# Attention: the first value product of a unit is issued ahead of the transposes of the rotated query

**Trace summary.** One profiled execution on the slowest core, in us unless ns is written; L12 is line 12 of the kernel. 1 busy time (PEld: TensorE's weight loads), 2 busy tenths in 40 slices (PEclk: granted clock), 3 DMA queues, 4 the chain that ended last, 5 costly groups with the idle time before them and its releaser, 6 DMA issues.

```text
span 899.9 us, 13237 instructions
## 1 busy us (share of the span) xinstructions
PE 761.4 (85%) x4153; PEld 609.9 (68%) x4156; DVE 656.9 (73%) x1297; ACT 391.9 (44%) x783; POOL 427.7 (48%) x420
## 2 busy tenths in 40 slices
PE   2606537599989999899989888889999999999995
PEld 2503323477766877677767777667888888888884
DVE  3896943667786768866696776587877877877876
ACT  1203323366755666656755655532222223323321
POOL 3064103455793667845594556421443443443440
PEclk9856868799999999999999999989999999999998
DMA  7313000000000000000000000000111111111101
GB/s 261 141 47 93 1 12 12 1 1 1 1 1 12 0 0 0 0 12 0 0 0 11 25 0 1 18 24 31 45 43 52 44 43 52 43 44 52 40 30 47
DMA packets 15468, 27.98 MB, mean 31 GB/s; under 512 B 1552, under 2 KB 8272, under 8 KB 15184
## 3 DMA queue, kind: packets, MB, share of 16 engines
q1 hardware_dynamic: 13904, 27.07, 9.1%
q10 hardware_dynamic: 1536, 0.56, 0.2%
HBM read 26.58 MB, written 1.05 MB: 31 GB/s over the span
## 4 chain that ended last, share of the span: by engine, by line
PE 65%; DVE 22%; issue 4%; ACT 4%; DMA 2%; SPq 1%; POOL 1%; DVEq 0%; ACTq 0%
PE ps L697 17%; PE ps L699 17%; PE ps L698 17%; PE ps L895 3%; PE ps L907 3%; PE ps L965 3%; DVE nmx L1295 3%; DVE paT_lo L1207 2%; PE ps L941 2%; DMA w2f<-in_w2T 1%; DVE qf L1372 1%; ACT qraw L638 1%; ACT qsq L642 1%; DVE XN L1089 1%; DVE big L1153 1%
## 5 line engine op out<-in xcount | busy, mean ns | idle before, releaser
L477 POOL TENSOR_TENSOR W_hi<-kst,numbers 128x768 fp32r<-128x768 f32 x34 | 50.1, 1474 | 157.3 <-PE ps L699 157.3
L454 POOL TENSOR_TENSOR pa<-pa,rin 128x384 f32<-128x384 f32 (+1 forms) x64 | 62.5, 977 | 130.2 <-DVE rin L1313 130.1
L1468 DVE SCALAR_TENSOR_TENSOR Y<-ps,c,Y 128x256 f32<-128x256 f32 x264 | 114.6, 476 | 0.6 <-PE ps L699 0.6
L697 PE MATMUL ps<-lnT_hi,W_hi 128*128 128x512 f32 x272 | 108.3, 398 | 0.0
L699 PE MATMUL ps<-lnT_hi,W_lo 128*128 128x512 f32 x272 | 107.6, 396 | 0.0
L698 PE MATMUL ps<-lnT_lo,W_hi 128*128 128x512 f32 x272 | 107.6, 395 | 0.0
L660 ACT ACTIVATE hT<-ps 128x512 f32<-128x512 f32 x68 | 40.7, 598 | 143.6 <-PE ps L699 143.6
L561 ACT ACTIVATE pa<-ps,nbq,qsc 128x384 f32<-128x384 f32 (+1 forms) x128 | 91.9, 729 | 8.9 <-DVE nbq L1302 8.9
L555 ACT ACTIVATE paT_hi<-ps 128x512 fp32r<-128x512 f32 x112 | 62.6, 596 | 68.0 <-PE ps L965 67.9
L1239 DVE TENSOR_TENSOR aT<-hT,ps 128x512 f32<-128x512 f32 x68 | 46.9, 689 | 61.4 <-ACT hT L660 61.4
L1207 DVE TENSOR_TENSOR paT_lo<-ps,paT_hi 128x512 fp32r<-128x512 f32 x112 | 73.4, 681 | 19.1 <-ACT paT_hi L555 19.1
(11 more groups left out here) (230 smaller groups left out, 1992.1 us busy)
## 6 DMA issues: line engine op xcount, KB each, us to landing
kst<-in_experts SPq DMA_DIRECT2D x34, 384.0 KB, 2.9
stag<-in_wq SPq DMA_DIRECT2D x2, 1024.0 KB, 8.5
stag<-in_wo SPq DMA_DIRECT2D x2, 1024.0 KB, 5.5
X<-in_x SPq DMA_DIRECT2D x4, 256.0 KB, 4.7
ctxT<-in_ctxT_in SPq DMA_DIRECT2D x1, 1024.0 KB, 12.2
ctx_sb<-in_ctx_in SPq DMA_DIRECT2D x1, 1024.0 KB, 15.1
ctB<-in_ctxT_in SPq DMA_DIRECT2D x4, 256.0 KB, 2.6
out_dram<-X SPq DMA_DIRECT2D x1, 1024.0 KB, 4.5
```

The costliest lines, as they stand in the source:

```text
L454: nc.gpsimd.tensor_tensor(pa[:, s, i, 0:n], pa[:, s, i, 0:n], rin[:, s, i:i + 1].to_broadcast([P, n]), ALU.mult).then_inc(pn_done, 1)
L477: link(nc.gpsimd.tensor_tensor(parts[0][:, to, :], W[:, e, :], numbers[:, 0:1].to_broadcast([P, EW]), ALU.mult), w_hi, x + 1)
L697: mm(out, lhs[0], rhs[0], start=start, stop=False)
L1468: nc.vector.scalar_tensor_tensor(out=Y[:, t, :], in0=src, scalar=c[:, t, bass.ds(e, 1)], in1=Y[:, t, :], op0=ALU.mult, op1=ALU.add).then_i ...
```

**Starting point.**

- time, median of 3 runs: 898.96 us (898.67 to 902.02)
- the profiled execution: 901.7 us, span 899.9 us
- PE busy over the span: 761.4 us (85%)
- VectorE busy: 656.9 us (73%)
- ScalarE busy: 391.9 us (44%)
- GpSimd busy: 427.7 us (48%)
- PE busy between 300 and 400 us (attention): 94.39 us, granted clock 1.00
- VectorE busy between 300 and 400 us: 75.20 us
- chain that ended last, by engine: PE 65%, DVE 22%, issue 4%, ACT 4%
- eviction of one bank by ScalarE (128x512, high part), mean: 596 ns
- low part by VectorE (128x512), mean: 681 ns

**Computes.**

```python
B, L, T = 4, 256, 256            # as called here: batch, queries, context tokens
q = rms_norm((x @ wq).reshape(B, L, 16, 128), q_norm_w)
k = rms_norm((x @ wk).reshape(B, L, 4, 128), k_norm_w)
v = (x @ wv).reshape(B, L, 4, 128)
k_ctx = rms_norm((ctx @ wk_ctx).reshape(B, T, 4, 128), k_norm_w)
v_ctx = (ctx @ wv_ctx).reshape(B, T, 4, 128)
q = q * cos + rotate_half(q) * sin
k = k * cos + rotate_half(k) * sin
scores = einsum('blhd,bmhd->bhlm', q, concat([k_ctx, k])) / sqrt(128) + causal mask
out = einsum('bhlm,bmhd->blhd', softmax(scores), concat([v_ctx, v]))
x = x + gate * (out.reshape(B, L, 2048) @ wo)
```

**Modification.** The first value product of a unit (key tile 0: three matmuls of 128x512) is issued on TensorE ahead of the four transposes of the rotated query of unit `j+2`. The other value products stay behind them. Nothing else moves, on no other engine, and all waits of each call go with it: the product's wait for `x3_done` (the addition into X) and for the low part of the transposed probabilities now stands ahead of the wait for `qf_done`.

```diff
                         pe.wait_ge(gate_exp, 1)
                         pe.wait_ge(tp_lo, norm_index(2) + 1)
                         gate(6, 4 * P, 2 * P)
+                    if old:
+                        values(j, 0)
                     if s2:
                         turn_query(j + 2)
                     if old:
-                        for k in range(keys(j)):
+                        for k in range(1, keys(j)):
                             values(j, k)
                     if j == UB - 2 and old and new:
                         turn_keys(0, 2)
```

**Estimate beforehand.** It took TensorE as nearly always the limit, except where VectorE finishes late. Losses of 4.7 us (units 0 and 5, last batch) less 1.5 gained made about 3 us slower: 902.0 us, between 898.3 and 905.8.

**Effect.** The kernel now needs 1.0% more time.

The changed kernel took 909.33 us (median of 6 runs, 908.27 to 911.27) beside 900.11 us (898.5 to 902.02, 6 runs) for the kernel before on the same chip: a ratio of 1.0103, 95% interval 1.0083 to 1.0124. It is about 9 us slower. The profiled execution took 911.27 us, with a span of 909.5 us.

The account below looks back on a forecast made before the run.

Parts of the forecast that it names:

- the waits that respond: On TensorE: the key tile's bank eviction wait, 1.5 us in six cases, and the wait for qf, 14.3 us in ten.
- the sign: Whole kernel: about 3 us slower; chances 0.06 faster by over 0.5%, 0.66 within 0.5%, 0.28 slower.
- the gap for qf: TensorE's 14.3 us wait before the transposes: looks fillable, but VectorE adds into X after qf and the product waits for X.
- the wait for the key tile: Wait for a key tile's eviction from the same bank, 0.3 us at most each: the product fills it, gaining 1 to 1.5 us.
- Unit 5: Product and transposes both stand behind X, so QT_lo on VectorE's chain comes some 0.9 us later; charged three times.
- Unit 6: It waits for qf too, but VectorE's chain of key work comes later and hides it; no loss charged.
- the last batch at 0.4 us: Last batch: a loss of 0.4 us, besides the 0.4 us charged for its unit 0.
- TensorE as the limit wherever the change acts: Attention stretches: TensorE nearly always the limit, 94 to 96% busy; the chain leaves it only where VectorE finishes late.
- unit 0 at 0.4 us: qf released the transposes at 396.34 and X ended at 396.68: a loss of 0.4 us, charged four times.
- unit 7 at nothing: The prediction's sum of losses has no term for unit 7.
- 3.9 for units 0 and 5: First three batches: losses of 0.4 us for each unit 0 and 0.9 us for each unit 5.

**Why the prediction was wrong.**

The change put the first value product of a unit ahead of the transposes of the rotated query on TensorE. The prediction named 902.0 us, about 3 us slower; the kernel took 909.33 us beside 900.11, 9.2 us slower.

**Main cause.** Where VectorE finishes late, it finishes the sum qf (which the transposes need) and only then the addition into X (which the product needs). Moved to the front, the product doesn't fill the wait for qf; it starts after X, and the transposes start after the product. In unit 0 TensorE stood idle for 1.12 us and not 0.54, the transposes started 1.37 us later, and TensorE's next output projection 0.70 us later. In the last batch, where the chain that ended last comes through VectorE in each of units 0 to 5, the late query costs more: half of the whole, 4.7 us. Both parts of the cause were moved by themselves. With only the wait for X put ahead of the transposes, the order of the work being the old one, the kernel took 905.1 us beside 901.0. With two products ahead of the transposes, the wait for X as long as with one (15.6 us in all beside 16.4), it took 921.9 us. And where VectorE issues the addition into X ahead of qf, so that the product does run during the wait for qf, the same reordering takes the kernel from 905.6 to 900.5 us.

**Right: the waits that respond, and the sign.** The prediction said that the product would not fill the gap for qf, because X comes behind it. The first product's wait for X went from 4.5 to 16.4 us while that for qf went from 14.3 to 7.4. It also said that the wait for the key tile would be filled, for 1 to 1.5 us. That wait is gone from the profile, and between TensorE's output projections units 1 to 4 of the first three batches became 0.33 us shorter per batch, 1.0 us in all; the change in these units alone took 901.4 us beside 900.5, a ratio of 1.0009 with 1 inside its interval, so that the gain can be seen in the units but not in the time. Unit 5 was charged 0.9 us, for a low part of the query that comes 0.9 us later; it measured 0.95 us in two batches, with the low part 0.92 us later in the third, and 1.55 us where its granted clock was 0.88. Unit 6 was taken as free, and from addition to addition it was: 14.6 us before at full clock, 14.6 us after.

**The step that failed most: the last batch at 0.4 us.** The prediction started from TensorE as the limit wherever the change acts, and gave this batch 0.4 us for one further wait for qf besides the 0.4 us of its unit 0. With the change in the last batch alone the kernel took 905.12 us beside 900.46, so this batch costs 4.7 us. TensorE wasn't nearly always busy there: 85 to 93% of units 1 to 5 before the change. VectorE carries the layer norm of the next part besides, and the chain that ended last runs through it in each of these units, so the delay of the query is paid in each: with the change in the last batch alone, units 2 and 4 grew by 1.11 and 0.92 us at full clock before and after.

The granted clock was lower in some of these units. In unit 3, most of TensorE's value products start 0.43 us apart, the lower of its two levels (1.2 GHz), against 0.23 elsewhere; the granted clock over that unit was 0.80 both in the changed kernel and with the change in the last batch alone, and 0.89 and 1.00 in two kernels that keep the old order there. TensorE had been idle for 0.94 us before unit 3's transposes of the norm, but so it had in the kernel whose clock stayed at 1.00, so this idle time alone doesn't explain the dip. In the changed kernel's own profile unit 4 was at 0.88 as well, which did not come again. The exact share of the clock wasn't settled, but it isn't the cause: the three runs of the changed kernel with a mean granted clock of 0.938 took 908.3 to 908.6 us, and the three of the kernel before at 0.938, in the later measurements, 899.2 to 899.7 us.

**Also too small: unit 0 at 0.4 us, and unit 7 at nothing.** For unit 0 the prediction charged X's end less qf's end. TensorE's idle time grew by 0.58 us, as the product starts 0.24 us after X's end where the transposes had started 0.05 us after qf's, and the output projection comes 0.70 us later; in the last batch the unit took 0.74 us longer. Measured between the additions into X, unit 0 took 1.28 to 1.29 us longer in both repeats of the first three batches (10.26 to 11.54 and 10.25 to 11.54), but of this 0.6 us came back in unit 1. Unit 7 lost 0.44 to 0.47 us; no run shows why.

The 0.6 us that unit 1 makes up arise on VectorE. ScalarE's copy of the late query is 1.30 us later. Behind it in ScalarE's program stand two exponentials of the next unit's softmax, so GpSimd's scaling of the probabilities starts 1.30 us later, and its rotation of the next query too. There VectorE meets it. Timeline of the changed kernel:

```profile
406.10 0.79 DVE L1304 TENSOR_TENSOR nbq<-nmx,qsc 128x2 f32<-128x2 f32 x1
...
406.13 0.74 POOL L423 TENSOR_TENSOR qt<-qraw,SW 128x256 f32<-128x256 f32 x1
```

and before:

```profile
403.12 0.73 POOL L423 TENSOR_TENSOR qt<-qraw,SW 128x256 f32<-128x256 f32 x1
...
403.67 0.19 DVE L1302 TENSOR_TENSOR nbq<-nmx,qsc 128x2 f32<-128x2 f32 x1
```

VectorE's product of two numbers per row took 0.79 us and not 0.19. It ends at 406.89, with GpSimd's rotation (406.87), and it did so before (403.86 beside 403.85). In six kernels that delay the transposes of this unit by 0 to 2.05 us, it ends within 0.02 us of that rotation, and its end is later by what the stretch between the additions grew (0.40, 0.48, 0.71, 1.30 and 2.01 us beside 0.40, 0.48, 0.70, 1.29 and 2.00). The Trainium skill ("SBUF — State Buffer", section "SBUF: two separate sides") says that a VectorE instruction with two SBUF inputs and a GpSimd instruction that reads SBUF take a shared pair of ports by an exclusive lock: the one that starts first has it for its whole instruction, and the other blocks. By that rule, the trace agrees: VectorE's instruction ends with GpSimd's. No run here removed the overlap alone. In unit 0 it cost the kernel nothing: the chain that ended last runs on TensorE from the first product at 398.66 to beyond 420 us, with 0.02 us between.

**Where the rest lies.** Last batch 4.7 us, units 1 to 4 of the other batches nothing measurable; by subtraction, not by a run of its own, some 4.5 us for units 0, 5 and 7 of three batches, where the prediction had 3.9 for units 0 and 5. In the traces the stretch from the first addition of unit 0 to that of the last batch grew by 5.1 us (314.8 to 319.9), with a lowered clock in two units of the kernel before and in three of the changed one.

**What to carry to other kernels.**

Before work is put into a wait, compare what releases the wait with what releases the work: if the same engine delivers both in order, and the filler's input second, the filler starts after the gap has closed and delays everything behind it. Reordering the producer was what let this filler pay (905.6 to 900.5 us for the pair), though its own cost ate the gain (901.0 us for the kernel before). Ask in each stage which engine sets the pace: the same reordering cost 0.7 us in a unit 0 whose chain runs on TensorE, nothing measurable where VectorE was ahead, and 4.7 us in the one batch where VectorE carried more work. And measure a unit on more than one engine: between VectorE's additions unit 0 seemed to lose 1.3 us, of which TensorE's own work lost 0.7.

**What the runs showed of the hardware.**

- An operation of VectorE on 128x2 elements with both inputs in SBUF took 0.14 to 0.16 us in each of the 27 cases of the kernel before in which no instruction of GpSimd ran beside it (from 180 us on), and up to 1.35 us beside one. In unit 0 of six kernels it ended within 0.02 us of GpSimd's instruction. In the changed kernel it had come 0.07 us before the end of one instruction of GpSimd and was held until the end of the next, 0.79 us in all.
- The granted clock of one and the same code varied between kernels whose last batch is equal: 1.00, 1.00, 0.89, 1.00 and 0.87 in units 1 to 5 of the kernel before, and 0.88, 1.00, 1.00, 1.00 and 0.77 where only earlier batches had been changed. It varied within one execution too: unit 6 of the kernel before took 15.29, 14.60 and 15.44 us in three batches, at 0.89, 1.00 and 0.89. One profile of a dip is no proof that a change caused it.
